# Expert stage of a transformer layer: new places for the router and result steps, a gated ring of five, and a later wait in the up-projection

**Trace summary.** The page is one execution under the profiler, slowest core; times in us unless marked ns, Lnnn a source line. Parts: engine busy times, 40 slices in busy tenths (PEclk is TensorE's granted clock), DMA queues, the critical chain, the costliest instruction groups (busy, mean ns, idle before and its releaser), DMA issues.

```text
span 2573.7 us, 36048 instructions
## 1 busy us (share of the span) xinstructions
PE 2363.8 (92%) x13182; PEld 1383.6 (54%) x13182; DVE 1626.4 (63%) x2803; ACT 1264.1 (49%) x1787; POOL 1832.7 (71%) x1350
## 2 busy tenths in 40 slices
PE   7799999999999999999999999999987988888988
PEld 4444454545454454545445454544445776766766
DVE  4656666575666656575666657565765666766664
ACT  1244444444444444444444444444445666666775
POOL 2476777778677777878677777867665767767777
PEclk7899999999999999999999999999999999999999
DMA  1000000000000000000000000000200000000000
GB/s 56 5 9 1 13 1 13 1 13 1 13 8 6 13 1 13 1 13 1 13 13 1 13 1 13 1 9 5 66 13 17 26 13 25 17 21 25 13 21 21
DMA packets 59418, 34.20 MB, mean 13 GB/s; under 512 B 4022, under 2 KB 58340, under 8 KB 58988
## 3 DMA queue, kind: packets, MB, share of 16 engines
q1 hardware_dynamic: 57452, 30.55, 4.2%
q10 hardware_dynamic: 1792, 1.36, 0.2%
HBM read 23.51 MB, written 8.39 MB: 12 GB/s over the span
## 4 chain that ended last, share of the span: by engine, by line
PE 55%; DVE 19%; POOL 11%; issue 8%; ACT 6%; DVEq 0%; DMA 0%; POOLq 0%; ACTq 0%; SPq 0%
PE ps_out L1287 11%; DVE neg_max L892 8%; PE ps_pair L1269 5%; PE ps_pair L1246 4%; ACT probs L665 4%; PE ps_pair L1275 3%; PE ps_pair L1271 3%; PE ps_pair L1273 3%; POOL probs_sum L572 3%; POOL gated_lo L590 3%; PE ps_prep L1230 2%; DVE x_norm L835 2%; PE ps_prep L1223 2%; PE ps_sum L1299 2%; POOL o_lo L582 2%
## 5 line engine op out<-in xcount | busy, mean ns | idle before, releaser
L892 DVE TENSOR_REDUCE neg_max<-ps_pair 128x2 f32<-128x1024 f32 x512 | 601.3, 1217 | 175.2 <-PE ps_pair L1246 175.2
L665 ACT ACTIVATE probs<-ps_pair 128x1024 f32<-128x1024 f32 x512 | 502.3, 1027 | 215.6 <-PE ps_pair L1275 213.4
L590 POOL TENSOR_TENSOR gated_lo<-gated,gated_hi 128x512 fp32r<-128x512 f32 x320 | 412.2, 1303 | 181.5 <-ACT gated_hi L720 180.4
L1287 PE MATMUL ps_out<-probs,v_sb 128*64 128x512 f32 x2048 | 497.2, 606 | 0.0
L572 POOL TENSOR_TENSOR probs_sum<-probs_sum,probs 128x1024 f32<-128x1024 f32 x128 | 304.6, 2380 | 214.4 <-ACT probs L665 214.4
L568 POOL TENSOR_TENSOR probs_sum<-probs 128x1024 f32<-128x1024 f32 x128 | 304.5, 2379 | 200.2 <-ACT probs L665 198.3
L575 POOL TENSOR_TENSOR probs_sum<-probs_sum,probs 128x1024 f32<-128x1024 f32 x128 | 302.8, 2366 | 18.9 <-POOL probs_sum L572 0.9
L862 DVE TENSOR_TENSOR rope_c<-ps_prep,cos_sb 128x256 f32<-128x256 f32 (+1 forms) x180 | 108.5, 603 | 255.6 <-PE ps_prep L1225 255.4
L710 ACT ACTIVATE hidden<-ps_pair,bias_cols 128x512 f32<-128x512 f32 x256 | 176.1, 688 | 146.8 <-PE ps_pair L1370 146.6
L675 ACT ACTIVATE o_t<-ps_out 128x512 f32<-128x512 f32 x128 | 76.4, 597 | 343.6 <-PE ps_out L1287 343.6
L1287 PEld LDWEIGHTS ps_out<-probs,v_sb 128*64 128x64 f32 x2048 | 124.6, 136 | 223.8 <-issue 223.8
(11 more groups left out here) (197 smaller groups left out, 4392.0 us busy)
## 6 DMA issues: line engine op xcount, KB each, us to landing
x_in<-in_L_attn_x_dram SPq DMA_DIRECT2D x16, 256.0 KB, 3.2
x_again<-in_L_attn_x_dram SPq DMA_DIRECT2D x16, 256.0 KB, 3.5
x_after_attention<-y_t SPq DMA_DIRECT2D x16, 256.0 KB, 2.4
x_in<-x_after_attention SPq DMA_DIRECT2D x16, 256.0 KB, 2.9
xe_again<-x_after_attention SPq DMA_DIRECT2D x16, 256.0 KB, 3.2
out_dram<-out_sb SPq DMA_DIRECT2D x16, 256.0 KB, 2.3
sel_raw<-const_sel_dram SPq DMA_DIRECT2D x1, 1024.0 KB, 7.6
spread_raw<-const_spread_dram SPq DMA_DIRECT2D x1, 1024.0 KB, 7.1
```

Source lines behind the costliest of these rows:

```text
L590: nc.gpsimd.tensor_tensor(gated_lo[:, g % SPLITS, :], gated[:, g % GATED, :], gated_hi[:, g % SPLITS, :].bitcast(F32), ALU.subtract).then_ ...
L665: nc.scalar.activation(probs[:, s % 4, :, :], ps_pair[s % 2][:], ACT.Exp).then_inc(exp_done, 1)
L892: nc.vector.reduce_max(neg_max[:, group % 2, qt, pair % GP:P:HD], ps_pair[i][:], AX_X, negate=True).then_inc(max_done, 1)
L1287: last = mm(ps_out[HD * j:HD * j + HD, :], v_sb[b % 2][:, kt, kv * HD:(kv + 1) * HD], probs[:, s % 4, j, :], start=(kt == 0), stop=(kt == ...
```

**Timings so far.**

| | value |
|---|---|
| median of 3 runs | 2577.43 us |
| profiled execution: its own time | 2575.82 us |
| profiled execution: span in the trace | 2573.7 us |
| mean granted TensorE clock | 0.984 |
| PE matmul busy | 2363.8 us, 92% |
| DVE busy | 1626.4 us, 63% |
| ACT busy | 1264.1 us, 49% |
| POOL busy | 1832.7 us, 71% |

**Task.**

```python
x = x + _layernorm(attention(_layernorm(x)))      # 16 batches of 512 tokens, D = 128
x = x + _layernorm(ffn(_layernorm(x)))

def ffn(xf, ...):                                 # E = 64 experts, K = 8, H = 32; 2 shared experts of 256
    probs = softmax(xf @ router_w + router_b)
    tw, ti = top_k(probs, K)
    tw = tw / sum(tw, axis=-1)
    for e in range(64):                           # lax.scan in the original
        h = silu(xf @ w1[e] + b1[e]) @ w2[e] + b2[e]
        acc += sum(where(ti == e, tw, 0)) * h
    shared = sum(silu(xf @ sw1[s] + sb1[s]) @ sw2[s] + sb2[s] for s in range(2))
    return acc + shared
```

**Modification.** The ring of gated tiles goes from four to five. The router's steps get new places within the slots; those of the first routed batch (ROUTER_FIRST) stay, and "rstd" (Pool's power of -1/2) gets a place of its own, apart from that of the statistics. The steps that finish a result get new places too, and Pool's power for it one slot ahead of VectorE's statistics. In the up-projection the wait for the activation that frees the PSUM bank of the hidden units comes behind the matmul that spreads the weights, ahead of the three that write the bank.

```diff
--- before.py
+++ after.py
@@ -61,7 +61,7 @@
     CHUNKS = EC + SC
     LEAD = 7
     ROUND_LAG = 2
-    HIDDEN, GATED, SPLITS = 3, 4, 8
+    HIDDEN, GATED, SPLITS = 3, 5, 8
     assert D == P and S == 512 and NB % 2 == 0 and NB >= 4
     assert (2 * (NB - 1)) % 3 == 0 and PERIODS == 16
 
@@ -383,13 +383,13 @@
         return 0 if o < 8 else 1 if o < 10 else 2
 
 
-    ROUTER_AT = {"stats": -13, "norm0": -11, "norm1": -10, "norm2": -9, "norm3": -8, "turn": -6, "split": -5,
-                 "logits": -4, "shift": -3, "exp": -2, "top": -1, "match": 0, "pick": 1, "weigh": 2,
-                 "turn_weights": 4, "copy": 5}
-    ROUTER_FIRST = {"stats": 0, "norm0": 1, "norm1": 1, "norm2": 1, "norm3": 2, "turn": 3, "split": 4,
+    ROUTER_AT = {"rstd": -15, "stats": -14, "norm0": -11, "norm1": -10, "norm2": -9, "norm3": -8, "turn": -5, "split": -4,
+                 "logits": -2, "shift": -1, "exp": 0, "top": 2, "match": 3, "pick": 4, "weigh": 5,
+                 "turn_weights": 8, "copy": 9}
+    ROUTER_FIRST = {"rstd": 0, "stats": 0, "norm0": 1, "norm1": 1, "norm2": 1, "norm3": 2, "turn": 3, "split": 4,
                     "logits": 5, "shift": 6, "exp": 7, "top": 8, "match": 8, "pick": 9, "weigh": 9,
                     "turn_weights": 11, "copy": 12}
-    Y_TURN, Y_STATS, Y_NORM, Y_SUM = 2, 4, 6, 8
+    Y_COPIED, Y_TURN, Y_STATS, Y_NORM, Y_SUM = 0, 3, 5, 8, 13
     ROUTE_PE = 3
     ROUTE = 8
 
@@ -612,10 +612,10 @@
                     gate_lo(b, c + LEAD)
                 elif left:
                     gate_lo(b.plus(1), c + LEAD - CHUNKS)
-                n = routed(b, c, "stats")
+                n = routed(b, c, "rstd")
                 if n:
                     rstd_of(2, n, norm_stat, norm_rstd, norm_chain, n.const + 1)
-                if not first and c == Y_STATS:
+                if not first and c == Y_STATS - 1:
                     rstd_of(3, b.plus(-1), post_stat2, post_rstd2, ye_chain, b.const)
 
         rstd_of(0, Batch(0), prep_stat, prep_rstd, prep_chain, 1)
@@ -1113,7 +1113,7 @@
                     weigh_hidden(b, c + LEAD)
                 elif left and c + LEAD >= CHUNKS:
                     weigh_hidden(b.plus(1), c + LEAD - CHUNKS)
-                if not first and c == 1:
+                if not first and c == Y_COPIED:
                     copy_ye(b.plus(-1))
                 for name, stage in ROUTER:
                     n = routed(b, c, name)
@@ -1357,12 +1357,12 @@
             if c == 0:
                 pe.wait_ge(split_dve, b.nth(1, 1))
                 pe.wait_ge(route_dve, b.nth(ROUTE, ROUTE))
-            if b.has(CHUNKS, c - 1):
-                pe.wait_ge(activated, b.nth(CHUNKS, c - 1))
             if c < EC:
                 if b.has(EC, max(c - 2, 0)):
                     pe.wait_ge(weighted, b.nth(EC, max(c - 2, 0)))
                 mm(ps_weight[c % 3], spread[:, c * P:(c + 1) * P], weight_t[b.parity][:], start=True, stop=True)
+            if b.has(CHUNKS, c - 1):
+                pe.wait_ge(activated, b.nth(CHUNKS, c - 1))
             cols = slice(c * P, (c + 1) * P)
             out = ps_hidden[c % 2]
             mm(out, w1_hi[:, cols], xe_hi[b.parity][:], start=True, stop=False)
```

**Forecast.** TensorE was taken to set the pace in the expert stage; gains near 59 us, less 3 for the exponentials and 6 for new waits, gave 50 us less, 2527 us. It predicted 2526 us, between 2509 and 2550.

**Outcome.** The kernel now needs 2.7% less time.

| | before | after |
|---|---|---|
| median | 2577.9 us (4 runs, 2575.8 to 2579.1) | 2508.1 us (4 runs, 2505.3 to 2509.5) |
| ratio, 95% interval | | 0.9729 (0.9715 to 0.9744) |
| profiled execution: time, span | 2575.8, 2573.7 us | 2509.2, 2507.1 us |
| PE, DVE, ACT, POOL busy | 92, 63, 49, 71% | 94, 66, 50, 73% |
| first to last matmul of the expert stage | 641.2 us | 575.5 us |

The kernel is 69.8 us faster. The stage is counted from the first spreading matmul to the last down-projection's; its 65.7 us are nearly all of the 66.6 us between the two spans.

The account below looks back on a forecast made before the run.

Parts of the forecast that it names:

- 6 us for new waits: VectorE's slots 3 to 9 become denser and Pool takes both powers in consecutive slots: 6 us of new waits added.
- TensorE sets the pace in this stage: In the expert stage TensorE is idle only at five places, once a batch each; other engines have slack between bursts.
- The three places: Logits, turn of x, turn of the result: one slot more behind what they need removes their waits, 42.5 us.
- the 8 us for time that the rows of waits leave out: Expert stage: each stall costs 0.1 to 0.2 us more than its row, at some 54 stalls, an estimated 8 us.
- The fifth gated tile: Up-projection behind a shared chunk's activation: ScalarE can go on while Pool is behind, taking most of the 8.8 us.
- the exponentials give back 3: Up-projection behind the exponentials: they move two slots later, away from two bias matmuls that filled their gap; 3 us added.
- the 50 us of the sum: Whole kernel: all gains and added costs together, 50 us less, 2527 us.
- 2515 us with the waits gone in full: Whole kernel: the time claimed if the waits went in full, 2515 us.
- its own 59 us: Expert stage: the gains together, before the costs for the exponentials and new waits, near 59 us.
- The strongest way to the other side: VectorE's and Pool's bunched steps delay weighted chunks about 4 us in 15 batches: 2583 us; slower by over 0.2%, chance 0.03.

**Why the forecast had the direction and missed the size.**

Measured were 2508.1 us, 69.8 less than before. The prediction was 2526 us, between 2509 and 2550, so the time lies just under the range. The main cause of the gain is the one that it named: once a batch, in the expert stage with its 16 batches, TensorE no longer waits ahead of the logits, ahead of the turn of x, ahead of the turn of the result and at an up-projection behind a shared chunk. The stage went from 641.2 to 575.5 us, a batch from 39.6 to 34.9.

What kept the sum too small is one term that did not come, 6 us for new waits, and two gains that were put 3.5 and 4 us too low. Point by point:

- **TensorE sets the pace in this stage, and the other engines have slack.** Right. ScalarE, VectorE and Pool are busier in the last slices than before, and nothing but the wait behind the exponentials shows up on TensorE once a batch.
- **The three places moved one slot behind remove their waits: 42.5 us, and about 6 of the 8 us for time that the rows of waits leave out.** Right, and small by 3.5 us: 19.7 (logits), 19.5 (turn of the result) and 12.8 (turn of x) are 52.0 us. The rows were read from 2000 us on, while the stage begins at 1923, so a batch or two was not in them. A slot was said to be over 1.5 us; the shortest of the kernel before, those of shared chunks, are 1.36, which is still over the 1.2 of the longest wait.
- **The fifth gated tile takes most of 8.8 us, and the exponentials give back 3.** The net of both in the up-projection is 12.0 us, against some 8 in the forecast. By the starts of the single matmuls the stall behind the shared chunk gave 12.3 us, where at most 10.8 were counted, and the exponentials took back 2.3; the rest is short waits without a row. With four tiles again the kernel took 7.9 us more, but by a new stall at the last up-projection of a batch and not by the old one at the second: that the fifth tile is what removed the old stall is not shown. (The prediction called the second the first.) The wait behind the exponentials grew from 0.67 to 0.95 us a batch, and with the router's steps at their old places, but for Pool's power and the statistics, it was 0.4 us, so that this direction was right.
- **New waits from VectorE's and Pool's denser slots: 6 us.** This is the step that failed: the denser slots were priced as new waits of TensorE, without a row that showed one. None came in the changed kernel: the time at the turn of the weights and at all other matmuls is 1.6 us less than before, not more, and the only wait of TensorE that comes once a batch is the one behind the exponentials. VectorE did become slower there (its step that picks the weights took 1533 instead of 786 ns on average), but that work lies slots ahead of the matmul that needs it. Without this term the sum is 2521 us; with the two gains at their measured size as well it is some 2513.

These three differences are 3.5, 4 and 7.6 us, of 15.7 between the 50 us of the sum and the 65.7 of the stage. Of the other 4 us up to the 69.8 of the medians, 0.9 lie outside the stage, and 3.2 are not in the pair of profiled executions. The prediction also said 2515 us with the waits gone in full; its own 59 us with nothing against them give 2518.

The sum also took each wait as a thing of its own, which can be moved or left alone. For the whole change that did no harm; for a part of it, it would have been badly wrong:

- With the result's steps at their old places and all else as changed, the kernel took 2582.3 us, more than before the change. One slot of one copy decides it: with the copy at slot 0 instead of 1 it took 2511.9. At slot 1 the copy stands on VectorE behind a weighting whose activation comes only after the exponentials and two table loads, 3.0 us in all.
- With the router's steps at their old places and all else as changed it took 2568.2 us. With Pool's power and the statistics alone at their new places it took 2529.3. The wait at the turn of x, 0.8 us a batch before the change, was 2.3 us in the first of these: TensorE came to the turn 2.3 us sooner, since its earlier waits of the batch were gone, and the normalised x came 0.9 us sooner, as its four normalisations took 5.0 us instead of 4.0.

The strongest way to the other side was said to be that bunched steps eat all of the gain, 2583 us. It did not happen in the change, but the 2582.3 us above are the same outcome from one place left behind.

Not tried was either of these places moved alone in the kernel before, so how much of the 69.8 us one of them brings without the rest is open.

**What to carry to other kernels.**

When long engine programs run side by side, list for each step not only what it needs, but what stands ahead of it in its own engine's program and what that waits for; a step that needs nothing new can be late behind one that does. A wait's row tells what it costs now, not what it costs when the other waits of the round are gone: the engine that waits comes sooner then, and the one that it waits for may not (0.8 us a batch became 2.3). And a term for new waits needs a row of its own or a reason; denser slots off TensorE's path cost TensorE nothing here. When a long step such as an exponential with its table loads is moved, move every short step that another engine waits for ahead of it.

**What the runs showed of the hardware.**

The same VectorE instruction, which picks the weights from two operands in SBUF, took 417 ns on average in one kernel, 786 in the kernel before, and 1533 in the changed kernel, always beside Pool's low parts. Groups of instructions, 2040 to 2440 us (count, then busy us, mean ns), kernel with the result's steps at their old places but the copy at slot 0:

```profile
L971 DVE SCALAR_TENSOR_TENSOR weights<-chosen,expo 128x256 f32<-128x256 f32 x11 | 4.6, 417 | 0.0
```

Changed kernel, same view:

```profile
L835 DVE TENSOR_SCALAR x_norm<-x_in,mean_var,rstd 128x128 f32<-128x128 f32 x47 | 55.4, 1218 | 0.4
...
L971 DVE SCALAR_TENSOR_TENSOR weights<-chosen,expo 128x256 f32<-128x256 f32 x11 | 16.9, 1533 | 0.0
```

It is not enough that Pool is busy: it was so in both cases. What differs is the moment. Timelines of short windows, which show the low parts one by one, of the kernel with the short pick:

```profile
2241.36 1.30 POOL L590 TENSOR_TENSOR gated_lo<-gated,gated_hi 128x512 fp32r<-128x512 f32 x1
...
2242.56 0.42 DVE L971 SCALAR_TENSOR_TENSOR weights<-chosen,expo 128x256 f32<-128x256 f32 x1
...
2242.61 1.52 POOL L590 TENSOR_TENSOR gated_lo<-gated,gated_hi 128x512 fp32r<-128x512 f32 x1
```

Of the kernel before:

```profile
2230.92 1.29 POOL L590 TENSOR_TENSOR gated_lo<-gated,gated_hi 128x512 fp32r<-128x512 f32 x1
...
2231.69 0.80 DVE L971 SCALAR_TENSOR_TENSOR weights<-chosen,expo 128x256 f32<-128x256 f32 x1
...
2232.15 1.50 POOL L590 TENSOR_TENSOR gated_lo<-gated,gated_hi 128x512 fp32r<-128x512 f32 x1
```

And of the changed kernel:

```profile
2239.40 1.29 POOL L590 TENSOR_TENSOR gated_lo<-gated,gated_hi 128x512 fp32r<-128x512 f32 x1
2239.44 1.53 DVE L971 SCALAR_TENSOR_TENSOR weights<-chosen,expo 128x256 f32<-128x256 f32 x1
```

In all three the pick ends about 0.3 us behind the low part that was under way when it started (0.32, 0.28 and 0.28 us), whether 0.10, 0.52 or 1.25 us of that part were left: its length is what is left of the low part plus about 0.3. The other batches from 2000 us on show the same within 0.02 us. It goes the other way too: the low part that starts during the pick takes 1.52 and 1.50 us instead of 1.29. So in these traces whichever of the two starts second takes longer. The normalisation that reads its data from PSUM (`out_sb`) took 403 to 407 ns in the kernels before and after, while the same operation from SBUF (`x_norm`) took 1061 and 1218 on average. The Trainium skill ("GPSIMD Engine Reference", Key points) says that GpSimd shares its SBUF interfaces with VectorE and contends with instructions that have two SBUF inputs or run in a two-port mode. The long pick, with its two inputs, and the undisturbed reader of PSUM agree with that. No run here takes Pool's work away to show it alone, so that the shared interfaces are the cause is argued from the times of start and end and not tried.

The exponentials cost ScalarE 3.0 us a batch: a table load of 1.28 us, 0.42 us of work, and a load of 1.28 us back, with 0.02 us between the end of a load and the activation behind it. The Trainium skill ("ScalarE: Activation LUTs", What ACT_TABLE_LOAD costs) gives 1283 ns for the load, and the trace agrees (1283 ns on average over 11 loads each way in the changed kernel). It adds 1380 ns of drain to every switch, which the timelines do not show: with the result's steps at their old places the rounding ahead of the first load ends at 2312.04 us, the load starts at 2312.06, and the exponentials start 0.02 us behind its end. Here the measurement decides, and a switch was 1.28 us.
